# The first expert units, their routing and the first row maxima in another order

### Which function is being tuned?

```python
# first attention (causal), 16 heads, DH = 8
scores = jnp.einsum('bhqd,bhkd->bhqk', q, k) * scale
att = jax.nn.softmax(jnp.where(causal, scores, -jnp.inf), axis=-1)
y = jnp.einsum('bhqk,bhkd->bhqd', att, v) ... @ Wc
x = x + _layernorm(y)
# experts on xf = layernorm(x), 2048 tokens
scores = sigmoid(xf @ gate_w.T); biased = scores + expert_bias
_, sel = top_k(biased, 2)                  # score of a token for its 2 experts
h = square(relu((xf[token] * score) @ w_up[e].T))      # bf16
routed = h @ w_down[e].T                               # bf16, summed over the 2 experts
shared = square(relu(xf @ shared_w_up.T)) @ shared_w_down.T
x = x + _layernorm(routed + shared)
```

### What was edited?

- All 20 maximum jobs of group 0 are in front of step 0, `max1` of group 0 is turned at the end of step 0, and group 1's jobs are spread over steps 0 to 7 as in every other group.
- Beside the last group, the norms, the turn and the gate come one step earlier, and the exponentials of the gate follow the step `GATE_AT` = 8 on ScalarE.
- VectorE does the whole routing of chunk 0 and four of nine operations of chunk 1 ahead of the last normalisation, the rest of chunk 1 behind it. Before, chunk 0 was routed there (four operations ahead, five behind), and chunk 1 beside the first units.
- TensorE turns the score parts and spreads two experts' scores ahead of the output projection of chunks 2 and 3; within a unit the spread comes ahead of the unit's matmuls.
- ScalarE copies a chunk's sum before it reads the unit. GpSimd splits the scores of chunk 1 and does the norms and the residual ahead of the first squares of the shared expert. `UNITS` and the places of VectorE's side work are shifted by a few entries.

```diff
-NORM_AT, SECOND_AT = (3, 6), (5, 8)
+NORM_AT, SECOND_AT = (2, 6), (4, 8)
-XN_AT, GATE_AT = 7, 9
+XN_AT, GATE_AT = 6, 8
-FIRST_OWN = (3, 3, 2)
-FIRST_AHEAD = (0, 0, 6, 3, 3, 3, 3, 2)
@@ Plan: jobs_beside has no case for group 0 any more; turned_amid returns [] for causal
+        if self.causal and i == 0 and n == 0:
+            rows.append(("max1", n))
@@
-for _word in ("e0 e1 s0 e2 e3 e4 e5 p1 x2 e6 x3 e7 g2 e8 g3 e9 s1 e10 e11 b0 e12 p2 e13 e14 e15 e16 e17 p3 s2 "
-              "e18 t0 e19 b1 e20 e21 e22 e23 e24 e25 s3 e26 e27 t1 b2 q0 e28 k1 e29 e30 v0 e31").split():
+for _word in ("e0 e1 s0 e2 e3 p1 e4 e5 e6 x2 e7 x3 e8 g2 e9 g3 s1 e10 e11 b0 e12 p2 e13 e14 e15 e16 e17 p3 s2 "
+              "e18 e19 t0 b1 e20 e21 e22 e23 e24 e25 s3 e26 t1 e27 q0 e28 k1 b2 e29 v0 e30 e31").split():
@@
-ROUTE_AT = {1: 0, 2: 15, 3: 20}
+ROUTE_AT = {2: 15, 3: 20}
@@ GpSimd
             score_parts(0)
+            score_parts(1)
             inv_std("post0", 2, 0)
             inv_std("post0", 3, 0)
-            score_parts(1)
             residual("post0", 2)
             residual("post0", 3)
-            shared_square(0)
             inv_std("post0", 2, 1)
             inv_std("post0", 3, 1)
+            shared_square(0)
@@ ScalarE
             attend(0, PLANS[0])
-            copy_yT(0)
             act.wait_ge(sem("esc3T_ps"), 1)
-            copy_parts(0, 0).then_inc(sem("esc3T"), 1)
+            copy_parts(GATE_BANK, 0).then_inc(sem("esc3T"), 1)
+            copy_yT(0)
...
-                if i == 6:
-                    norm("post0", 1, 2, x_tile, XN)
-                    norm("post0", 1, 3, x_tile, XN)
+                if i in (6, 7):
+                    norm("post0", 1, i - 4, x_tile, XN)
@@ VectorE
-            attend(0, PLANS[0], beside_first0, lambda: route_first(range(4)), lambda: route_first(range(4, ROUTE_STEPS)))
-            for c in (2, 3):
-                branch_moments(0, c)
+            def route_before():
+                route_first(0, range(ROUTE_STEPS))
+                route_first(1, range(4))
+
+            attend(0, PLANS[0], beside_first0, route_before, lambda: route_first(1, range(4, ROUTE_STEPS)))
...
             for u in range(AHEAD):
                 scale_in(u)
+            for c in (2, 3):
+                branch_moments(0, c)
@@ TensorE
-            pe.wait_ge(sem("taken0"), PLANS[0].all)
-            turn_y(0, 2)
-            turn_y(0, 3)
-            project_out(0, 2)
-            project_out(0, 3)
...
-            turn_parts(0, 0).then_inc(sem("esc3T_ps"), 1)
+            turn_parts(GATE_BANK, 0).then_inc(sem("esc3T_ps"), 1)
+
+            pe.wait_ge(sem("taken0"), PLANS[0].all)
+            turn_y(0, 2)
+            turn_y(0, 3)
...
             for u in range(AHEAD):
                 spread_score(u)
+            project_out(0, 2)
+            project_out(0, 3)
             for i in range(len(UNITS) + ADD):
+                if behind(i, -AHEAD) is not None:
+                    spread_score(behind(i, -AHEAD))
                 if i < len(UNITS):
                     do_unit(i)
-                if behind(i, -AHEAD) is not None:
-                    spread_score(behind(i, -AHEAD))
```

More of the change, by code:

```diff
@@ L102, in __init__ @@
         self.front = self.n_jobs - sum(not ahead for b in self.beside for ahead, _ in b)
-        if causal:
-            self.front -= sum(FIRST_OWN)
-            assert sum(FIRST_AHEAD) == self.n_jobs
         self.half = next(i for i, (qh, _) in enumerate(self.steps) if qh == 1)
@@ L125, in jobs_beside @@
     def jobs_beside(self, n, i):
[L127 to L135, removed]
         jobs = [(n + ahead, jj) for ahead, jj in self.beside[i] if n + ahead < NG]
@@ L141, in turned_amid @@
         if self.causal:
-            return [("max1", 0)] if n == 0 and i == len(FIRST_OWN) - 1 else []
+            return []
         if i == self.first_max + 2:
@@ L292 @@
                   21: ("moments", 0, 0), 23: ("norm", 0, 0), 26: ("moments", 1, 0), 28: ("norm", 1, 0),
-                  34: ("moments", 0, 1), 36: ("norm", 0, 1), 39: ("moments", 1, 1), 41: ("norm", 1, 1),
-                  46: ("rest", 0, 0), 47: ("moments", 0, 2), 48: ("rest", 0, 1), 49: ("part", 0, 0),
-                  50: ("part", 0, 1), 51: ("norm", 0, 2)}
-ROUTE_AT = {1: 0, 2: 15, 3: 20}
+                  33: ("moments", 0, 1), 35: ("norm", 0, 1), 38: ("moments", 1, 1), 40: ("norm", 1, 1),
+                  44: ("rest", 0, 0), 46: ("rest", 0, 1), 47: ("part", 0, 0), 48: ("moments", 0, 2),
+                  49: ("part", 0, 1), 50: ("norm", 0, 2)}
+ROUTE_AT = {2: 15, 3: 20}
 ROUTE_STEPS = 9
@@ L436, in build @@
         esc3 = esc3_cols[:, :, 0:3 * E].rearrange("p t (e i) -> p t e i", e=E)
-        esc_rest = probs[:, 0, 2, 0:TILES * E].rearrange("p (t e) -> p t e", t=TILES)
+        esc_rest = sb("esc_rest", [P, TILES, E])
         esc3T = YT[:, :].bitcast(BF16)[:, 0:B * T]
@@ L851, in attend @@
                             copy_out(0, plan.n * n + plan.half)
-                if L == 0:
-                    gate_exp(0)
-                    gate_exp(1)
+                        if L == 0 and n == NG - 1 and s == GATE_AT:
+                            gate_exp(0)
+                            gate_exp(1)
                 copy_out(1, plan.n * NG)
@@ L956, in _ @@
             for i in range(len(UNITS) + SUM):
+                u = behind(i, SUM)
+                if u is not None and u % E == E - 1:
+                    c = u // E
+                    act.wait_ge(sem("eacc"), u + 1)
+                    act.activation(OS[:, c % 2, :], bank(7), ACT.Copy).then_inc(sem("moe_sum"), 1)
                 if i < len(UNITS):
@@ L973, in _ @@
                     round_out(u)
[L974 to L979, removed]
             norm("post1", 0, 3, lambda c, t: ps[:, 7, P * t:P * t + P], TMP)
@@ L1258, in route_step, with route_first @@
                     dve.tensor_tensor(sc, sc, chosen[:, t], ALU.mult).then_inc(sem("chosen"), 1)
-            def route_first(steps):
+            def route_first(c, steps):
                 for j in steps:
-                    route_step(0, j)
-            attend(0, PLANS[0], beside_first0, lambda: route_first(range(4)), lambda: route_first(range(4, ROUTE_STEPS)))
-            for c in (2, 3):
-                branch_moments(0, c)
+                    route_step(c, j)
+            def route_before():
+                route_first(0, range(ROUTE_STEPS))
+                route_first(1, range(4))
+            attend(0, PLANS[0], beside_first0, route_before, lambda: route_first(1, range(4, ROUTE_STEPS)))
             def route_beside(i, place):
@@ L1645, in _ @@
             attend(0, PLANS[0], lambda jj: None)
-            pe.wait_ge(sem("taken0"), PLANS[0].all)
-            turn_y(0, 2)
-            turn_y(0, 3)
-            project_out(0, 2)
-            project_out(0, 3)
             pe.wait_ge(sem("moe_bf"), 4)
             pe.wait_ge(sem("bias3"), BIAS_STEPS)
+            pe.wait_ge(sem("gate_exp"), 2)
             def turn_parts(at, c):
@@ L1661, in turn_parts @@
                 return ins
-            turn_parts(0, 0).then_inc(sem("esc3T_ps"), 1)
-            pe.wait_ge(sem("yT0"), CHUNKS)
-            pe.wait_ge(sem("gate_exp"), 2)
+            turn_parts(GATE_BANK, 0).then_inc(sem("esc3T_ps"), 1)
+            pe.wait_ge(sem("taken0"), PLANS[0].all)
+            turn_y(0, 2)
+            turn_y(0, 3)
             def spread_score(u):
```

### What did one profiled run look like?

How to read it: one execution, slowest core, us unless ns; L and a number is a source line. 1 busy time by engine, 2 the same in 40 slices (tenths; PEclk the granted TensorE clock), 3 DMA queues, 4 the chain that set the end, 5 groups by cost and what they waited for, 6 DMA issues and landing times.

```text
span 851.5 us, 17402 instructions
## 1 busy us (share of the span) xinstructions
PE 711.7 (84%) x6973; PEld 279.6 (33%) x6973; DVE 683.3 (80%) x1183; ACT 579.3 (68%) x1129; POOL 138.0 (16%) x279
## 2 busy tenths in 40 slices
PE   4956999999999875878676999999999999997276
PEld 4522234334333342433331222222222222234266
DVE  5595877797778555777689999999999999875864
ACT  1242577777777756756644989999999898886160
POOL 6222100000000224233142000000000000023140
PEclk9975799999999997989976999999999999999586
DMA  9690011011100000000742010101011000000001
GB/s 280 221 237 27 3 40 41 20 25 40 41 4 3 3 1 1 0 1 1 215 108 86 3 40 3 40 3 39 12 31 40 2 3 3 2 3 2 1 1 49
DMA packets 25548, 35.66 MB, mean 42 GB/s; under 512 B 5705, under 2 KB 12580, under 8 KB 25124
## 3 DMA queue, kind: packets, MB, share of 16 engines
q1 hardware_dynamic: 25468, 34.55, 15.0%
HBM read 20.52 MB, written 14.02 MB: 41 GB/s over the span
## 4 chain that ended last, share of the span: by engine, by line
PE 44%; DVE 34%; ACT 9%; issue 5%; DMA 4%; POOL 3%; SPq 1%; POOLq 0%; DVEq 0%; ACTq 0%
PE ps L1498 15%; DVE nmax L1123 13%; PE ps L1467 10%; DVE nmax_far L1123 10%; PE ps L1438 6%; ACT probs L846 4%; PE ps L1407 1%; ACT OS L835 1%; DVE nmax_far L1126 1%; DVE bn L1010 1%; DMA TK<-stack 1%; DMA X<-x_in 1%; PE ps L1522 1%; PE ps L1571 1%; PE ps L1480 1%
## 5 line engine op out<-in xcount | busy, mean ns | idle before, releaser
L846 ACT ACTIVATE probs<-ps 128x512 f32<-128x512 f32 (+1 forms) x832 | 438.0, 579 | 122.4 <-PE ps L1467 69.5
L1123 DVE TENSOR_REDUCE nmax<-ps 128x2 f32<-128x1024 f32 (+1 forms) x224 | 265.7, 1198 | 15.1 <-PE ps L1438 12.1
L1498 PE MATMUL ps<-probs,Vx 128*9 128x256 f32 x3328 | 250.9, 377 | 9.8 <-ACT OS L835 7.6
L1123 DVE TENSOR_REDUCE nmax_far<-ps 128x2 f32<-128x1024 f32 (+1 forms) x160 | 190.4, 1190 | 8.9 <-PE ps L1438 6.3
L1438 PE MATMUL ps<-TK,TQ 48*128 48x512 bf16 (+3 forms) x896 | 164.4, 379 | 33.0 <-DVE nmax L1123 14.8
L1467 PE MATMUL ps<-TQ,TK 51*128 51x512 bf16 (+3 forms) x896 | 161.7, 369 | 9.5 <-DMA TQ<-nmaxd 4.0
L1467 PEld LDWEIGHTS ps<-TQ,TK 51*128 51x128 bf16 x896 | 41.3, 93 | 172.1 <-ACT probs L846 149.3
L1498 PEld LDWEIGHTS ps<-probs,Vx 128*9 128x9 f32 x3328 | 51.8, 88 | 125.7 <-issue 64.7
L627 POOL TENSOR_TENSOR nmax<-nmax,zeros 128x16 bf16<-128x16 f32 x32 | 7.1, 221 | 473.7 <-DVE nmax L1131 411.0
L1438 PEld LDWEIGHTS ps<-TK,TQ 48*128 48x128 bf16 x896 | 43.6, 96 | 74.4 <-DVE nmax L1123 34.3
L1447 PE MATMUL ps<-half_bf 64*128 64x128 bf16 (+2 forms) x384 | 29.1, 230 | 0.0
(11 more groups left out here) (240 smaller groups left out, 797.3 us busy)
## 6 DMA issues: line engine op xcount, KB each, us to landing
stack<-arena SPq DMA_DIRECT2D x8, 768.0 KB, 4.2
TQ<-stack SPq DMA_DIRECT2D x32, 192.0 KB, 3.6
TK<-stack SPq DMA_DIRECT2D x32, 192.0 KB, 4.5
stack<-arena SPq DMA_DIRECT2D x8, 512.0 KB, 4.6
stack<-arena SPq DMA_DIRECT2D x8, 256.0 KB, 2.4
arena<-down_in SPq DMA_DIRECT2D x1, 1536.0 KB, 7.2
X<-x_in SPq DMA_DIRECT2D x2, 512.0 KB, 6.4
TMP<-rope_in SPq DMA_DIRECT2D x1, 1024.0 KB, 10.5
```

The costliest lines, as they stand in the source:

```text
L846: act.activation(probs[:, s % 2, j, 0:width], ps[:, second_bank(L, n, s, j), 0:width], ACT.Exp, scale=SCALE).then_inc(exps, 1)
L1123: dve.tensor_reduce(dst[:, :, pairs[0]], ps[:, at:at + 2, 0:keys], AX.X, ALU.max, negate=True)\
L1498: ins = pe.matmul(ps[32 * j:32 * j + VW, VALUE_BANK, q0:q1], Vx[:, n, kt, j, :], probs[:, s % 2, j, off:off + q1 - q0], start=(first and p ...
```

### What were the times without the change?

| what | value |
|---|---|
| profiled execution, its own time | 853.25 us |
| its span in the profile | 851.5 us |
| busy TensorE (PE) | 711.7 us, 84% |
| busy VectorE (DVE) | 683.3 us, 80% |
| busy ScalarE (ACT) | 579.3 us, 68% |
| busy GpSimd (POOL) | 138.0 us, 16% |
| granted TensorE clock, 60 to 80 us, 80 to 90, 90 to 100 | 0.59, 0.50, 0.70 |
| granted TensorE clock, 100 to 320 us | 1.00 in every stretch looked at |
| granted TensorE clock, 320 to 340 us, 340 to 360 | 0.70, 0.95 |

### What was expected?

No engine was taken as full where the change acts; a chain of latencies bounds the first attention's start. Gains of 4 + 0.5 + 4.5 = 9 us, less a little for returning waits, gave 845.0 us, range 840.0 to 851.0.

### What happened to the run time?

Change in run time: -1.6%.

The changed kernel takes 839.69 us (838.04 to 842.61, 4 runs) against 853.95 us before: a ratio of 0.9842, 95% interval 0.9812 to 0.9873, so 14.3 us less. Its profiled execution took 842.61 us (span 840.8 us), the slowest of the four, and the kernel before's 853.25 us (span 851.5 us): between the two traces stand 10.7 us.

A forecast was written before the change was run, and what follows sets the result against it.

The forecast's parts named there:

- The start: First attention's beginning: reductions fill the wait for max0, max1 leaves and step 3 starts earlier; 4 us gained and kept.
- The second half of the step: First attention from step 3: group 1's maxima are as far as before and VectorE sets the pace; no further gain.
- The strongest way to the other side: Longer front keeps TensorE's clock low, 3 us lost; projection 2 us late, experts close nothing; about 857 us; slower: chance 0.08.
- The other half of that case: End of first attention: routing ahead of the last normalisation delays the projection by 2 us; experts close none of it.
- From the gate to the first expert: Gate's exponentials to first scaling, 8 us: little won, since the projection must still precede the first expert on TensorE; 0.5 us.
- The experts' first third: First experts: without chunk 1's routing there, GpSimd's residual begins near 322 and waits mostly close; 4 us of nearly 7.
- The early sum copies: Rest of the experts' list, near VectorE's pace: copying sums earlier gives perhaps 0.5 us.
- a little: Deduction from the 9 us sum for waits that return elsewhere; no size given.

The follow-up runs named there:

- the start alone: Only the new plan of the first attention (maxima in front, earlier turn of max1, even spread) put into the kernel before: 846.66 us, ratio 0.9915.
- start and routing: Kernel before plus the new first-attention plan, earlier routing of chunk 1, norms and gate, and GpSimd's new order; old spreads, copies and list: 845.89 us, again 843.65 us.

### Why was the prediction right in direction and short in size?

**The main cause.** The kernel became 14.3 us faster (839.69 against 853.95 us) by two parts that add up, and both close waits between engines. With the new plan of the first attention alone it took 846.66 us against 854.18 (7.5 us less); with everything but that plan, 846.58 (7.6 less). At the start step 3 comes 6.1 us earlier, because VectorE reduces through a wait of 3.93 us and TensorE no longer waits 3.46 us for maxima in the middle of step 2. Behind it, the way from the last copy of the values in the first attention to the second attention took 117.1 us with the start alone and 105.5 in the changed kernel. Of these 11.6 us the kernels in between give 6.2 to the early copies of the sums, 3.6 to the spreads ahead of the projection, 1.1 to the earlier routing and 0.7 to the order of the list and its side work; 3 to 4 us were given back elsewhere. The forecast was 845.0 us in a range of 840.0 to 851.0, about 9 us less; the median is 0.3 us under the low end, every large term had the right sign, and the sum was too small.

**The start was counted at 4 us and brought 8.0.** The forecast had step 3 begin 4.5 us earlier, and said that group 1's maxima would then be as far as before and VectorE would set the pace from there. Step 3 began at 83.83 instead of 88.70 us, 4.9 us earlier and, counted from the first reduction, 6.1. With only the front changed and the old spread of group 1's maxima it was 3.9, so 2.2 more are the even spread: six maxima in one heap no longer stand in TensorE's program ahead of step 3 (each of these from one trace). The second half of the step is what failed. From step 3 to the merged maxima of group 1 it took 18.2 us before and 16.3 after; 1.9 us came behind the point where the forecast stopped counting, and there TensorE ran at a granted clock of 0.95 to 1.00 where it had been at 0.50 and 0.66. So not VectorE alone set the pace there.

The 5.96 us for which ScalarE waited ahead of step 3 were also read as the time of a transfer. Before, TensorE did this:

```profile
80.34 0.26 PE L1513 MATMUL ps<-ident_bf,nmax 128*128 128x128 bf16 x1 [3.46 <-POOL nmax L633]
...
85.53 0.61 PE L1438 MATMUL ps<-TK,TQ 48*128 48x512 bf16 x2 [0.21 <-DVE nmax L1123]
...
87.09 1.04 PE L1498 MATMUL ps<-probs,Vx 128*9 128x256 f32 x8
88.06 0.61 PE L1467 MATMUL ps<-TQ,TK 51*128 51x512 bf16 x2
```

It idled 3.46 us ahead of the turn of max1, and from there to step 3's scores at 88.06 it had no wait above 0.62 us: it worked through the maxima and the values of step 2 at half clock. The last rows of max1 were issued at 83.0 us. If they took the 2.25 us of max0's last rows, they were there near 85.2, an estimate; so the transfer was hidden behind work for the last 3 us. The wait of 3.46 us is what the forecast did not see. In the changed kernel it is 0.26 us. With the old spread of group 1's maxima it is 0.94 us, and these 2.5 us less are most of the 3.9 us by which step 3 came earlier in that kernel.

**The strongest way to the other side did not come.** The strongest case for slower was a longer time at half clock at the start. ScalarE starts step 0 5.5 us later, at 73.76 us against 68.31, near the 5 us that were said. The row of before:

```profile
68.31 1.08 ACT L846 ACTIVATE probs<-ps 128x512 f32<-128x512 f32 x2 [9.74 <-PE ps L1480]
```

In the changed kernel the granted clock is 0.95 from 80 to 86 us; before it was still 0.50 there and 1.00 only from 98 on. The group's steps are packed denser, and the clock is back earlier rather than later. Before, it had risen once, to 0.74 and 0.83 between 74 and 80 us, and fell to 0.50 behind TensorE's wait of 3.46 us. The Trainium skill states in "TensorE: Matmul & The Clock Gate", section "What's actually happening", that the throttled state is the default and that activity releases it. The changed kernel agrees: TensorE is busy 5.42 of the 6 us from 74 to 80, and the clock is up behind them. The kernel before agrees less well, since TensorE was busy 10.2 of the 12 us from 80 to 92 and the clock stayed at 0.50 throughout; here the measurement decides.

The other half of that case did come, and was outweighed: with the routing moved and the old order of TensorE, the first scaling came 3.2 us later, and the experts won back 3.9.

**From the gate to the first expert 0.5 us were counted.** By the forecast's own measure, from the gate's exponentials to the first scaling, it was 0.75 us (8.00 and 7.25), but the exponentials had moved too; from the last copy of the values it was 3.2 us. The forecast held that the projection must precede the experts on TensorE, and did not count that the scaling can come ahead of it. With the routing of chunk 1 in front but the old order of TensorE, the way from the last copy of the values to the first scaling grew from 7.14 to 10.36 us. With the score parts turned and two experts spread ahead of the projection it is 3.98 us in the changed kernel, and 3.9 to 4.6 in the four others that do so. The early spreads, with the order of ScalarE's copies and VectorE's scaling that belongs to them, pay for the routing and 3.2 us more over the kernel before; the first expert starts when the projection ends, as the forecast said, but its scaling and the next ones are then done.

**The experts' first third: right mechanism, right size, but its price left out.** The step said that chunk 1's routing beside the first units held GpSimd's residual and that moving it closes 4 us of waits. Before, GpSimd did wait 7.57 us for that routing just ahead of the residual. With the routing moved, and GpSimd's order with it, the residual starts 3.7 us behind the first scaling instead of 11.4, and first to last scaling shrinks by 3.9 us. Since 3.2 us of that are paid in front, only 1.1 us reach the start of the second attention (116.0 us from the last copy of the values instead of 117.1); timed, the kernel took 843.65 and 845.89 us in two sets of runs against 846.66 with the start alone, a difference within their intervals.

**The early sum copies were counted, with the rest of the list, at perhaps 0.5 us. This step failed.** With the sum copy put back alone the kernel took 843.76 us instead of 839.69 (the intervals overlap), and from the last normalisation to the second attention 109.9 us instead of 103.7. A copy of 0.6 us stood behind the reading of a unit; TensorE, which must start the next chunk's sum in the same bank, waited 1.80, 1.27 and 1.27 us for it, and its matmuls ran 2.2 us longer at the lower clock. With the early copy the three waits are 0.34 us in all. The trace of the kernel before had shown such waits (1.80, 1.27 and 1.80 us), but the forecast looked only at the first chunk's stretch:

```profile
354.94 0.38 PE L1765 MATMUL ps<-probs,ident_bf 128*128 128x512 bf16 x1 [1.80 <-ACT OS L979]
...
379.30 0.58 PE L1765 MATMUL ps<-arena,ident_bf 128*128 128x512 bf16 x1 [1.27 <-ACT OS L979]
...
397.79 0.38 PE L1765 MATMUL ps<-arena,ident_bf 128*128 128x512 bf16 x1 [1.80 <-ACT OS L979]
```

The new list, the new places of VectorE's side work and the two norms account for the other 0.7 us.

**What was given back was forecast as "a little".** The stretch of the last group grew from 34.5 to 37.5 us and the second attention's start from 23.4 to 27.8. In the second, TensorE stayed at half clock about 10 us longer, most of them fully busy. The section "HAM oscillation — how this bites in real kernels" of "TensorE: Matmul & The Clock Gate" in the Trainium skill tells this pattern: a wait for a transfer throttles the clock and the work behind it starts cold, at a cost of half of the throttled time. By that rule about 10 us more at half clock cost 5 us, an estimate from the page's figure; 4.3 were lost, so the cost agrees. The cause agrees in part: between 402 and 420 us TensorE waited 1.6 us for a transfer, but 4.5 us for VectorE's reductions. Kernels with the same order of instructions behind the first attention lost 1.1 us here (with everything but the start), 2.3 (with the old spread) and 4.3, so the size is not fixed by the order of the work. Yet these three are the ones with the new list and the early sum copy together, and the four without lost nothing (23.3 to 23.5 us against 23.4), so the loss may come with that order; why was not shown. It may be why the profiled execution of the changed kernel is its slowest; other executions have no trace, so that stays open. In the last group the new order alone costs nothing that shows: the kernel with the new start and the moved routing has the same instructions up to the last copy of the values as the changed one, and took 33.2 us to there at a granted clock of 1.00, where the kernel before took 33.1. The changed kernel took 35.7 us, with the clock down to 0.66 from 285 to 290 us and 0.75 from 300 to 305. So 2.5 of the 3.0 us go with the clock; what brought it down there stays open.

### What carries over to other kernels?

A short copy that frees an accumulator bank is worth more than its length says: where one engine's program puts it behind a read that has to wait, the engine that needs the bank stands still, once a chunk, and what follows it waits too; so count such waits over all chunks and not only in the stretch where the change seems to act. Where an engine starves behind a transfer, look also at what its partner was doing by its own program: part of such a wait can be a heap of its own work, which an even spread closes, or one instruction placed where its input is not yet ready, which holds all that is behind it (3.46 us here). Moving work off a busy stretch is priced where it lands: here 3.9 us were won and 3.2 paid, until the order of the partner engine was changed too.

### What did the runs show of the hardware?

The granted clock made the same code differ by several microseconds. Three kernels with the same instructions in the second attention's start took 24.5, 25.7 and 27.8 us for it, as the clock came back 15, 17 and 23 us behind the first maximum; in the slowest TensorE was busy 11.85 of 12 us in a row at a granted clock of 0.50. The last group, up to the last copy of the values, took 33.2 us at a granted clock of 1.00 and 35.7 where it fell, with the same instructions.

And one execution of the kernel with start and routing took 3,229.97 us, its other seven 842.23 to 846.61. Its trace puts the time on TensorE alone: it is busy for 3,188.6 us (709.1 in the same kernel's other profile), and the matmuls with the values take 1,508 ns in the mean instead of 376, while ScalarE's exponentials take 578 ns (580) and VectorE's reductions 1,206 (1,199). The records show a granted clock of 1.00 throughout, so they do not show what slowed it; the cause stays open.
